# Moving pairwise products from GpSimd to VectorE in a DLRM interaction kernel, with its tile loops written out

## The chip, the cores and the metric

The kernel runs on one core of a Trainium2 chip. The metric is device time in microseconds (us); less is better. Five engines work side by side and meet only at semaphores: TensorE (PE in the profile, with PEld for its weight loads), VectorE (DVE), ScalarE (ACT), GpSimd (POOL) and SyncE (SP), which here only starts DMAs.

## The reference

The reference is a small recommendation model. For 1024 samples it looks up 16 rows of 256 numbers in 16 tables, forms all pairwise products of the 16 features, contracts them with 16 weight vectors, applies a bias and ReLU and sums over the 256 columns. Two more layers of the same kind use the sums of the layer before in place of one factor. The three sums and 16 dense numbers go through a three-layer tower.

```python
e = jnp.stack([tbl_0[ids[:, 0]], ..., tbl_15[ids[:, 15]]], axis=1)     # (1024, 16, 256)
xk = x                                                                  # x = e
for i in range(3):
    z = jnp.einsum('bfe,bge->bfge', x, xk).reshape(B_, 256, E_)
    z = jnp.einsum('bcl,oc->bol', jnp.swapaxes(z, 1, 2), Ws[i]) + bs[i][None, :, None]
    z = jnp.sum(jax.nn.relu(z), axis=-1)                                # (1024, 16)
    outs.append(z)
    xk = jnp.broadcast_to(z[:, :, None], (B_, F_, E_))
h = jnp.concatenate([*outs, dense_ctx], axis=1)
h = jnp.maximum(h @ W_top1 + b_top1, 0.0)
h = jnp.maximum(h @ W_top2 + b_top2, 0.0)
y = h @ W_top3
```

Inputs and outputs are 32-bit floats.

## The kernel before

The 1024 samples are eight tiles of 128, t = 0 to 7. The 16 features of a tile are eight pairs, and pair j is step j of the tile.

The way of one step is this. GpSimd gathers the two feature rows by an indirect DMA each (line 328). TensorE turns them into a PSUM bank (`turn`, line 796), of which there are four, so that a bank is used by step j and again by step j + 4. ScalarE copies the bank to `xt` in SBUF (line 430). Then the new pair is multiplied with the features of all earlier pairs, the "other features", 2j of them. This work is divided between two engines by a table: GpSimd takes the first `POOL_G[..][j]` other features (`multiply`, lines 343 and 346), VectorE the rest (lines 655 and 658). One other feature is 512 numbers in each partition (two new features by 256 columns). Products lie in a ring of slots, and the slots of step 7 are those of steps 3 to 5 again.

TensorE contracts the products in seven rounds per tile (`product_round`, line 822). Round 0 needs step 3, round 1 step 4, round 2 step 5, rounds 3 and 4 step 6, rounds 5 and 6 step 7; each waits for both engines' products of that step. Step 7 of either engine may overwrite its slots only after round 2 of the same tile.

Layer 0 of tile t - 1 is finished inside tile t. After round 2 of tile t TensorE folds the sums of tile t - 1 (`fold_z0`), ScalarE copies them to `h` (line 471), and VectorE may then start the first of four instructions that scale layers 1 and 2 (`scale_layer`, line 704); ScalarE sums what they write (`sum_layer`, line 488). The first scale, called the z0 scale below, stands in VectorE's order behind step 6 of tile t. VectorE's order in a tile is: a scale, steps 1, 2, 3, a scale, step 4, a scale, step 5, step 6, the z0 scale, and step 7 in two halves. The scale that stands between step 3 and step 4 is called the step-4 scale below; it waits for sums that ScalarE makes after TensorE has been through rounds 3, 4 and 5, the squares and two turns. The last tile has some of this in another order.

GpSimd's order in a tile is fixed too: steps 2 to 7 of products, then the products within each pair (`multiply_odd`, line 355); between them it issues the gathers for the tile after. The table that says which:

```python
GATHERED_AT = [[], [], [0], [1, 2], [3], [4], [], [5, 6, 7]]
```

Tiles 0, 1, 2 and 7 are written out in the program, tiles 3 to 6 are a loop of two passes with two tiles each, on every engine (`over_tiles`). `POOL_G` has a row for even and one for odd tiles; tile 0 has no products on GpSimd; the last tile has a row of its own.

Of the kernel before, what the change touches and what calls it, by code (L numbers as in the profile page):

```python
# [17 lines left out]
TILES = B // P  # L18
# [34 lines left out]


POOL_G_FIRST = [0] * STEPS
POOL_G = [[0, 0, 1, 1, 2, 2, 3, 2], [0, 0, 1, 1, 2, 2, 2, 2]]
POOL_G_LAST = [0, 1, 2, 3, 3, 4, 4, 4]

GATHERED_AT = [[], [], [0], [1, 2], [3], [4], [], [5, 6, 7]]

# [1 line left out]
N_DVE = STEPS  # L62
N_POOL = sum(g > 0 for g in POOL_G[0])

# [14 lines left out]
def pool_features(t, parity):  # L79

    if isinstance(t, int) and t in (0, TILES - 1):
        return POOL_G_LAST if t else POOL_G_FIRST
    return POOL_G[parity]


def pool_count(t, j):

    if isinstance(t, int) and t == 0:
        return 0
    g = POOL_G_LAST if isinstance(t, int) and t == TILES - 1 else POOL_G[0]  # L90
    return N_POOL * (t - 1) + sum(n > 0 for n in g[:j + 1])
# [17 lines left out]
def build(nc, dense_ctx, ids, tables, W_top1, b_top1, W_top2, b_top2, W_top3, Ws, bs, out):  # L109
    with ExitStack() as ctx:  # L110
# [98 lines left out]

        def over_tiles(eng, tile):  # L210

            for t in range(3):
                tile(t, t % 2)
            with eng.Fori(0, (TILES - 4) // 2) as pair:
                tile(2 * pair + 3, 1)
                tile(2 * pair + 4, 0)
            tile(TILES - 1, (TILES - 1) % 2)

        def loads(t, parity):

# [61 lines left out]
        @block.sync  # L282
        def _(sp):
            sp.dma_start(idx[:, 0, :], ids_t[0]).then_inc(idx_loaded[0], 16)
            sp.dma_start(idx[:, 1, :], ids_t[1]).then_inc(idx_loaded[1], 16)
            sp.dma_start(w_rows[:, :], Ws.rearrange("l o e -> (l o) e")).then_inc(weights_loaded, 16)
            sp.dma_start(vec_rows[0:4, :], b_top1.rearrange("(c p) -> c p", p=P)).then_inc(weights_loaded, 16)
            sp.dma_start(vec_rows[4:6, :], b_top2.rearrange("(c p) -> c p", p=P)).then_inc(weights_loaded, 16)
            sp.dma_start(vec_rows[6:8, :], W_top3.rearrange("(c p) o -> c (p o)", p=P)).then_inc(weights_loaded, 16)
            sp.dma_start(bias_all[:, :], bs.rearrange("l o -> (l o)").partition_broadcast(P)).then_inc(weights_loaded, 16)  # L290
            sp.dma_start(w1[:, :], W_top1).then_inc(weights_loaded, 16)
            sp.dma_start(w2[:, :, :], W_top2.rearrange("(c p) n -> p c n", p=P)).then_inc(weights_loaded, 16)
            sp.dma_start(h[:, 0, LAYERS * F:H_IN], ctx_t[0]).then_inc(ctx_loaded[0], 16)
            sp.dma_start(h[:, 1, LAYERS * F:H_IN], ctx_t[1]).then_inc(ctx_loaded[1], 16)

            def load_idx(t, parity):

                sp.wait_ge(turned, STEPS * (t - 1))
                sp.dma_start(idx[:, parity, :], ids_t[t]).then_inc(idx_loaded[parity], 16)

            def load_ctx(t, parity):

                sp.wait_ge(h_turned, t - 1)
                sp.dma_start(h[:, parity, LAYERS * F:H_IN], ctx_t[t]).then_inc(ctx_loaded[parity], 16)

            load_idx(2, 0)
            load_idx(3, 1)
            with sp.Fori(0, TILES // 2 - 2) as pair:
                for parity in range(2):
                    load_idx(2 * pair + 4 + parity, parity)  # L310
                    load_ctx(2 * pair + 2 + parity, parity)
            load_ctx(TILES - 2, 0)
            load_ctx(TILES - 1, 1)
            sp.wait_ge(score_copied, TILES)
            sp.dma_start(out.rearrange("b o -> o b"), score[:, :]).then_inc(out_written, 16)
            sp.wait_ge(out_written, 16)

        @block.gpsimd
        def _(pool):
# [84 lines left out]
            for j in range(STEPS):  # L404
                gather(0, j)
            over_tiles(pool, tile)
            finish(TILES - 1, (TILES - 1) % 2)

        @block.scalar
        def _(act):  # L410
# [197 lines left out]

            act.wait_ge(setup_step, SETUP_STEPS)
            over_tiles(act, tile)  # L610
            finish(TILES - 1, (TILES - 1) % 2)

        @block.vector
        def _(dve):
# [154 lines left out]

            zero = x_ps[0][:, 0, 0:1]  # L770
            over_tiles(dve, tile)
            finish(TILES - 1, (TILES - 1) % 2)

# [264 lines left out]
```

## Time and profile before

| What | Value |
|---|---|
| Time, median of three runs | 328.25 us (328.18 to 329.16) |
| Profiled execution, span from first to last instruction | 327.2 us |
| GpSimd busy | 266.2 us, 81% |
| VectorE busy | 278.8 us, 85% |
| TensorE busy | 250.0 us, 76% |
| ScalarE busy | 226.3 us, 69% |

The profile gives the span of one execution; the time has about 1 us more around it (328.25 less 327.2). Busy time leaves out semaphore and DMA-issuing instructions, and the time that GpSimd takes between two gathers is therefore shown as idle, although nothing else is waited for.

### The profile page before, as it was taken

The numbers are of one execution on the slowest core, as the hardware profiler recorded it, in microseconds if no ns is written. First come the engines' busy times: TensorE is split into PE (matmuls) and PEld (weight loads), VectorE is DVE, ScalarE is ACT, GpSimd is POOL, SyncE is SP. The second block draws the span as 40 slices with busy tenths as digits, with TensorE's granted clock in tenths as the row PEclk, the third lists the DMA queues.
The fourth block names the chain that finished last, engine by engine and source line by source line (L and its number), as shares of the span: only waits on it lengthen the run. The fifth ranks groups of instructions, "written<-read, shape, count | busy, mean of one in ns | idle before, by whom it ended". The sixth has DMA issues, their size and how long they took to land.

```text
span 327.2 us, 5905 instructions
## 1 busy us (share of the span) xinstructions
PE 250.0 (76%) x2107; PEld 115.1 (35%) x2107; DVE 278.8 (85%) x161; ACT 226.3 (69%) x698; POOL 266.2 (81%) x188
## 2 busy tenths in 40 slices
PE   0549897489487898689786977689768888888457
PEld 0423243133232246223532245124432246333355
DVE  0699999589995989979899979989895999797760
ACT  1324534168944976868897897698875986989983
POOL 5777798998889988898889988898889989994220
PEclk9999997999877997989999999799996997999875
DMA  4434312112221032112221032112221030000000
GB/s 116 136 99 113 101 48 81 49 35 56 74 82 49 3 99 81 48 34 63 72 79 50 1 96 81 48 32 65 69 75 48 1 98 1 3 1 2 1 3 1
DMA packets 9304, 17.94 MB, mean 55 GB/s; under 512 B 4553, under 2 KB 5121, under 8 KB 9282
## 3 DMA queue, kind: packets, MB, share of 16 engines
q0 software_dynamic: 6144, 16.79, 17.9%
q1 hardware_dynamic: 3138, 0.87, 1.2%
q8 instruction: 13, 0.21, 0.3%
q14 instruction: 9, 0.07, 0.1%
HBM read 17.64 MB, written 0.00 MB: 54 GB/s over the span
## 4 chain that ended last, share of the span: by engine, by line
POOL 40%; PE 20%; issue 18%; ACT 13%; DVE 6%; DMA 3%; POOLq 0%; ACTq 0%; DVEq 0%
POOL rows L328 18%; POOL prod L346 17%; PE acc L822 13%; ACT y L488 7%; POOL prod L343 3%; DMA rows<-in_tbl,idx 2%; DVE prod L658 2%; DVE prod L655 2%; PE x_ps L796 2%; POOL odd L355 2%; PE x_ps L925 2%; DVE y L704 2%; ACT diag L439 1%; ACT xt L430 1%; ACT relu L449 1%
## 5 line engine op out<-in xcount | busy, mean ns | idle before, releaser
L328 POOL DMA_INDIRECT rows<-in_tbl,idx x128 | 122.3, 955 | 35.6 <-issue 32.2
L655 DVE TENSOR_TENSOR prod<-xt,x_ps 128x1024 f32<-128x1024 f32 (+9 forms) x48 | 147.7, 3123 | 1.5 <-ACT xt L430 1.4
L822 PE MATMUL acc<-prod,w 128*32 128x512 f32 x896 | 119.0, 653 | 37.6 <-POOL prod L346 19.3
L488 ACT ACTIVATE y<-y,bias_all 128x256 f32<-128x256 f32 x232 | 114.6, 502 | 0.3 <-DVE y L704 0.2
L704 DVE TENSOR_TENSOR y<-p_ps,h 128x2048 f32<-128x2048 f32 (+2 forms) x34 | 69.0, 2045 | 25.5 <-ACT h L471 15.9
L346 POOL TENSOR_TENSOR prod<-xt 128x1024 f32<-128x1024 f32 (+2 forms) x30 | 83.1, 2786 | 0.3
L430 ACT COPY xt<-x_ps 128x512 f32<-128x512 f32 x64 | 36.5, 582 | 54.2 <-PE x_ps L796 54.1
L822 PEld LDWEIGHTS acc<-prod,w 128*32 128x32 f32 x896 | 27.4, 115 | 95.6 <-issue 69.3
L796 PE MATMUL x_ps<-ident,rows 128*128 128x128 f32 x256 | 44.6, 309 | 20.2 <-DMA rows<-in_tbl,idx 19.8
L658 DVE TENSOR_TENSOR prod<-xt,x_ps 128x3072 f32<-128x3072 f32 (+2 forms) x16 | 53.0, 3346 | 0.0
L796 PEld LDWEIGHTS x_ps<-ident,rows 128*128 128x128 f32 x256 | 31.5, 157 | 48.3 <-issue 34.4
L488 ACT ACTIVATION_READ_ACCUMULATOR y<-y,bias_all 128x1 f32 x232 | 45.2, 195 | 0.0
L355 POOL TENSOR_TENSOR odd<-xt 128x2048 f32<-128x2048 f32 x8 | 36.8, 4595 | 0.0
L449 ACT ACTIVATE relu<-acc,bias_bank 128x512 f32<-128x512 f32 (+1 forms) x40 | 25.9, 651 | 13.8 <-PE acc L822 13.8
L439 ACT ACTIVATE diag<-xt 128x1024 f32<-128x1024 f32 x32 | 33.8, 1059 | 0.0
L925 PE MATMUL mlp<-hid,w 128*128 128x128 f32 x80 | 12.8, 327 | 7.8 <-ACT hid L502 7.8
L343 POOL TENSOR_TENSOR prod<-xt 128x512 f32<-128x512 f32 x13 | 16.8, 1289 | 0.2
L393 POOL TENSOR_TENSOR y<-p_sb,h 128x1280 f32<-128x1280 f32 x3 | 7.1, 2372 | 10.4 <-ACT y L488 5.2
L471 ACT COPY h<-mlp 128x16 f32<-128x16 f32 x7 | 1.2, 172 | 20.7 <-PE mlp L896 20.7
L822 PE MATMUL acc<-diag,w_half 128*32 128x512 f32 x128 | 15.4, 597 | 0.0
L865 PE MATMUL acc<-xt,w 128*32 128x512 f32 x128 | 15.4, 598 | 0.0
L925 PEld LDWEIGHTS mlp<-hid,w 128*128 128x128 f32 x80 | 11.7, 232 | 10.2 <-ACT hid L502 10.2
(74 smaller groups left out, 147.1 us busy)
## 6 DMA issues: line engine op xcount, KB each, us to landing
rows<-in_tbl,idx POOLq DMA_INDIRECT x128, 2.7
w<-in_W_top SPq DMA_DIRECT2D x1, 512.0 KB
idx<-in_ids SPq DMA_DIRECT2D x8, 8.0 KB, 1.8
w<-in_W_top SPq DMA_DIRECT2D x1, 128.0 KB
h<-in_dense_ctx SPq DMA_DIRECT2D x8, 8.0 KB, 1.7
w_rows<-in_L_rec_Ws SPq DMA_DIRECT2D x1, 48.0 KB
bias_all<-in_L_rec_bs SPq DMA_DIRECT2D x1, 24.0 KB
vec_rows<-in_b_top SPq DMA_DIRECT2D x1, 2.0 KB
```

Source lines behind the costliest of these rows:

```text
L328: pool.indirect_dma_start(out=rows[:, f, :], out_offset=None, in_=tables[f], in_offset=bass.IndirectOffsetOnAxis(ap=idx[:, parity, f:f + 1 ...
L346: pool.tensor_tensor(out_, old_x.unsqueeze(1).to_broadcast([P, 2, n, FE]), new_x.unsqueeze(2).to_broadcast([P, 2, n, FE]), ALU.mult).then_ ...
L355: pool.tensor_tensor(odd[:, :, :], by_pair[:, :, 0, :], by_pair[:, :, 1, :], ALU.mult).then_inc(odd_mult, 1)
L430: act.copy(xt[:, parity, 2 * j:2 * j + 2, :], x_ps[j % XBANKS][:, :, :]).then_inc(copied, 1)
L439: act.activation(diag[:, 4 * q:4 * q + 4, :], xt[:, parity, 4 * q:4 * q + 4, :], ACT.Square).then_inc(squared, 1)
L488: last = act.activation(y[:, half, :, i, :], y[:, half, :, i, :], ACT.Relu, bias=bias_all[:, o:o + 1], accum_out=h[:, parity, o:o + 1])
L655: dve.tensor_tensor(out_, a, b, ALU.mult).then_inc(dve_mult, 1)
L658: dve.tensor_tensor(out_[:, feature, :, :], xt[:, parity, g0:g1, :], b, ALU.mult).then_inc(dve_mult, 1)
L704: dve.tensor_tensor(y[:, half, :, i:i + n, :].rearrange("p c o (i g) -> p c (o i) g", g=F), a.unsqueeze(3).to_broadcast([P, F // 4, n * 4, ...
L796: last = pe.transpose(x_ps[j % XBANKS][:, f, half * P:(half + 1) * P], rows[:, 2 * j + f, half * P:(half + 1) * P], ident[:, :])
L822: last = pe.matmul(acc[ACC_OF_BANK[k]][32 * c:32 * c + 32, 0:cols], weights[:, half, :], groups[c][:, :, half * P:(half + 1) * P], start=( ...
L925: last = pe.matmul(tower(t, m), w2[:, c, m * P:(m + 1) * P], hid1[:, c, :], start=(c == 0), stop=(c == H1 // P - 1))
```

## The change

GpSimd's share of the products is made smaller and more even, and VectorE takes what GpSimd gives up. In even tiles steps 4, 5 and 6 give up one other feature each, in odd tiles steps 4 and 5 one each, in the last tile steps 5, 6 and 7 one each. The work that is computed in all stays the same. The loops over tiles on all engines become straight code.

```diff
-POOL_G = [[0, 0, 1, 1, 2, 2, 3, 2], [0, 0, 1, 1, 2, 2, 2, 2]]
-POOL_G_LAST = [0, 1, 2, 3, 3, 4, 4, 4]
+POOL_G = [[0, 0, 1, 1, 1, 1, 2, 2], [0, 0, 1, 1, 1, 1, 2, 2]]
+POOL_G_LAST = [0, 1, 2, 3, 3, 3, 3, 3]
...
         def over_tiles(eng, tile):
 
-            for t in range(3):
+            for t in range(TILES):
                 tile(t, t % 2)
-            with eng.Fori(0, (TILES - 4) // 2) as pair:
-                tile(2 * pair + 3, 1)
-                tile(2 * pair + 4, 0)
-            tile(TILES - 1, (TILES - 1) % 2)
...
-            with sp.Fori(0, TILES // 2 - 2) as pair:
+            for pair in range(TILES // 2 - 2):
                 for parity in range(2):
                     load_idx(2 * pair + 4 + parity, parity)
                     load_ctx(2 * pair + 2 + parity, parity)
```

## Rows read from the trace of the kernel before

**Rows 1.** The page: busy time, share of the span and instructions of each engine.

```profile
PE 250.0 (76%) x2107; PEld 115.1 (35%) x2107; DVE 278.8 (85%) x161; ACT 226.3 (69%) x698; POOL 266.2 (81%) x188
```

**Rows 2.** Timeline of GpSimd, step 2: start, duration, line, operation, count.

```profile
156.74 1.29 POOL L343 TENSOR_TENSOR prod<-xt 128x512 f32<-128x512 f32 x1
...
193.97 1.30 POOL L343 TENSOR_TENSOR prod<-xt 128x512 f32<-128x512 f32 x1
...
230.16 1.29 POOL L343 TENSOR_TENSOR prod<-xt 128x512 f32<-128x512 f32 x1
```

**Rows 3.** Groups by line and form, GpSimd: busy us, mean ns | idle before <-releasers.

```profile
L328 POOL DMA_INDIRECT rows<-in_tbl,idx x128 | 122.3, 955 | 35.6 <-issue 32.2 <-DMA idx<-in_ids 1.3 <-PE acc L822 0.9
L346 POOL TENSOR_TENSOR prod<-xt 128x1024 f32<-128x1024 f32 x22 | 52.3, 2384 | 0.3
L343 POOL TENSOR_TENSOR prod<-xt 128x512 f32<-128x512 f32 x13 | 16.8, 1289 | 0.2
```

**Rows 4.** Groups by line and form, VectorE.

```profile
L704 DVE TENSOR_TENSOR y<-p_ps,h 128x2048 f32<-128x2048 f32 x27 | 61.7, 2289 | 25.0 <-ACT h L471 15.9 <-ACT y L488 7.3 <-ACT p_sb L479 1.8
L655 DVE TENSOR_TENSOR prod<-xt,x_ps 128x5120 f32<-128x5120 f32 x4 | 21.9, 5480 | 0.0
L655 DVE TENSOR_TENSOR prod<-xt,x_ps 128x4608 f32<-128x4608 f32 x3 | 14.8, 4948 | 0.0
L658 DVE TENSOR_TENSOR prod<-xt,x_ps 128x3584 f32<-128x3584 f32 x2 | 7.7, 3880 | 0.0
```

**Rows 5.** Timeline of tile 4, from GpSimd's step 5 to VectorE's z0 scale.

```profile
171.41 2.38 POOL L346 TENSOR_TENSOR prod<-xt 128x1024 f32<-128x1024 f32 x1
173.84 1.93 PE L822 MATMUL acc<-prod,w 128*32 128x512 f32 x16 [2.26 <-POOL prod L346]
176.43 2.29 DVE L704 TENSOR_TENSOR y<-p_ps,h 128x2048 f32<-128x2048 f32 x1
```

**Rows 6.** Timeline of VectorE, tile 4 to tile 5: z0 scale to z0 scale.

```profile
187.36 5.60 DVE L655 TENSOR_TENSOR prod<-xt,x_ps 128x1024 f32<-128x1024 f32 x3
194.63 2.29 DVE L704 TENSOR_TENSOR y<-p_ps,h 128x2048 f32<-128x2048 f32 x1 [1.66 <-ACT y L488]
...
213.78 2.29 DVE L704 TENSOR_TENSOR y<-p_ps,h 128x2048 f32<-128x2048 f32 x1 [1.68 <-ACT h L471]
```

**Rows 7.** Timeline of tile 1: GpSimd's step 5, round 2, z0 scale.

```profile
61.85 2.35 POOL L346 TENSOR_TENSOR prod<-xt 128x1024 f32<-128x1024 f32 x1
64.31 1.93 PE L822 MATMUL acc<-prod,w 128*32 128x512 f32 x16 [2.21 <-issue]
66.80 2.29 DVE L704 TENSOR_TENSOR y<-p_ps,h 128x2048 f32<-128x2048 f32 x1 [4.82 <-ACT h L471]
```

**Rows 8.** Timeline of tile 2: step 5, round 2, z0 scale, step-4 scale of tile 3.

```profile
98.02 2.37 POOL L346 TENSOR_TENSOR prod<-xt 128x1024 f32<-128x1024 f32 x1
100.49 3.55 PE L822 MATMUL acc<-prod,w 128*32 128x512 f32 x16 [2.23 <-issue]
104.60 2.29 DVE L704 TENSOR_TENSOR y<-p_ps,h 128x2048 f32<-128x2048 f32 x1 [3.84 <-ACT h L471]
122.29 2.29 DVE L704 TENSOR_TENSOR y<-p_ps,h 128x2048 f32<-128x2048 f32 x1 [1.15 <-ACT y L488]
```

**Rows 9.** Timeline of tile 3 to tile 4: round 2, step-4 scale.

```profile
137.71 3.47 PE L822 MATMUL acc<-prod,w 128*32 128x512 f32 x16 [2.27 <-POOL prod L346]
159.54 2.29 DVE L704 TENSOR_TENSOR y<-p_ps,h 128x2048 f32<-128x2048 f32 x1 [0.96 <-ACT y L488]
```

**Rows 10.** Timeline of VectorE, the last tile and the first scale behind it that waits.

```profile
251.49 2.29 DVE L704 TENSOR_TENSOR y<-p_ps,h 128x2048 f32<-128x2048 f32 x1 [3.27 <-ACT h L471]
...
269.00 4.49 DVE L704 TENSOR_TENSOR y<-p_ps,h 128x2048 f32<-128x2048 f32 x2 [0.37 <-ACT y L488]
...
285.66 2.29 DVE L704 TENSOR_TENSOR y<-p_ps,h 128x2048 f32<-128x2048 f32 x1 [1.85 <-ACT p_sb L479]
...
297.24 2.29 DVE L704 TENSOR_TENSOR y<-p_ps,h 128x2048 f32<-128x2048 f32 x1 [1.70 <-ACT y L488]
```

## The prediction

> **What bounds the kernel now.** I read the page first, then the timeline of GpSimd, then that of VectorE, then for VectorE's waits what ended last.
>
> No engine is busy all the time on the page; VectorE leads with 278.8 us, GpSimd follows with 266.2 [rows 1]. The average misleads. GpSimd's idle time lies almost all in front of the gathers, 35.6 us over 128 of them, of which 32.2 wait for nothing that the profile shows [rows 3]: some 0.3 us of issuing per gather, beside 955 ns that the page counts. So GpSimd has no pause from tile 1 to the last, and the period of a tile is what its instructions add up to: 37.23 us for the even tile 4 and 36.19 for the odd tile 5, from step 2 to step 2 [rows 2], a mean of 36.71. The difference of 1.04 is the one other feature that an even tile has more.
>
> VectorE is not full. Its full-size scales waited 25.0 us in all, 15.9 of them for the copy of layer 0's sums to `h` [rows 4]. The reader is to follow one such wait back. In tile 4 GpSimd's step 5 ends at 171.41 + 2.38 = 173.79. Round 2 on TensorE starts at 173.84, after a wait that the profile puts down to that product, and the z0 scale starts at 176.43 [rows 5]. In tile 1 VectorE had nothing to do for 4.82 us, GpSimd's step 5 ended at 64.20, round 2 came at 64.31, the z0 scale at 66.80 [rows 7]; tile 2 repeats it with 3.84 us [rows 8]. That round's wait is called "issue" there, but it ends 0.1 us behind GpSimd's product in both, so it is the same wait. So GpSimd sets the pace, and the place where VectorE feels it is step 5, through round 2.
>
> The second thing that VectorE waits for is at the step-4 scale: 1.66 us in tile 5 [rows 6], 1.15 and 0.96 in tiles 3 and 4 [rows 8, 9]. Behind it stands a chain that starts with round 2 too: rounds 3 to 5 on TensorE, then the sums on ScalarE. From round 2 to the step-4 scale it took 194.63 - 173.84 = 20.79 us in tile 4 [rows 5, 6], 21.80 in tile 2 and 21.83 in tile 3 [rows 8, 9].
>
> **The change, part by part.** *GpSimd.* One other feature costs it 2384 - 1289 = 1095 ns [rows 3]. An even tile loses three, an odd one two, so both come to 37.23 - 3.29 = 33.94 and 36.19 - 2.19 = 34.00 us. Steps 4 and 5, the two ahead of the round that matters, lose one each in every tile 1 to 6.
>
> *VectorE.* One other feature costs it 5480 - 4948 = 532 ns, the same as from the 3584 to the 4608 form halved (534) [rows 4]; no new form appears, since these three sizes are steps 4, 5 and 6 of the new tile. Added: 15 features in tiles 1 to 6 and 3 in the last tile, 18 x 0.533 = 9.6 us of work. A tile without waits is 213.78 - 176.43 = 37.35 in tile 5, less its two waits 1.66 and 1.68 [rows 5, 6], 34.01, plus two features, 35.08; I take 35.0, because two waits less also let two instructions overlap their neighbours (187.36 + 5.60 shows three products in less time than their forms add up to; some 0.08 each). So VectorE, at 35.0, becomes the longer engine, ahead of GpSimd's 34.0 and below today's 36.71.
>
> The rate of the products could suffer where both engines work. GpSimd's step 5 of tile 1 took 2.35 us, most of it beside an idle VectorE, the one of tile 4 took 2.38 beside a busy one [rows 5, 7]: at most 1%, so VectorE's price is taken plain. The Trainium skill (GPSIMD Engine Reference, 1. Specifications) says that the two share their SBUF interfaces and contend where VectorE reads two SBUF inputs; here one input is the PSUM bank, no run shows the other case, and by that rule too the sum stays.
>
> *Does GpSimd still hold anyone up?* Its step 7 must wait for round 2 of the same tile. From there to its step 5 in the next tile is a period less two gathers (2.5) and step 6 (2.38): 34.0 - 4.9 = 29.1 us. Round 2 lasts at most 3.55 [rows 8], so step 5 ends 32.7 us after round 2 began, against 35.0 that VectorE needs. A cover of 2.3 us; nothing queued behind it (products within pairs, gathers, and through the gathers the turns) is late.
>
> *The step-4 scale.* Once VectorE's own step 5 releases round 2, VectorE comes to the step-4 scale after step 6 (5480 ns [rows 4], less the 0.08 of overlap, 5.40) and the stretch from the z0 scale to the end of step 3, 187.36 + 5.60 - 176.43 = 16.53 us [rows 5, 6], 21.9 in all. The chain of TensorE and ScalarE takes 21.8 with round 2 at TensorE's lower clock (3.55 us, against 1.93 at the full clock [rows 5, 8]). That is a tie, with 0.1 us to spare. At the full clock the chain is 21.8 - 1.6 = 20.2, with room of 1.7, part of which goes to the turn of step 2, which then waits for VectorE's step 6.
> TensorE waited 2.23 us before the slow round and 2.26 before the quick one [rows 5, 8], so the wait alone doesn't decide. The Trainium skill (TensorE: Matmul & The Clock Gate, HAM oscillation) says that gaps in TensorE's work let its clock fall, and it speaks against this change, since TensorE will now wait for VectorE ahead of round 2, instead of GpSimd. By that rule every round 2 would be slow, which is the 21.8 case; of the four in the rows two were [rows 5, 7, 8, 9]. The sum would be the same by both, as long as no further round is slow. With one more round of the chain at the lower clock (1.6 us) VectorE waits 1.5.
>
> *The loops.* The chain from round 2 to the step-4 scale took 21.80 us in tile 2, which was written out, and 21.83 from tile 3, in the loop [rows 8, 9]: no gain is visible. A loss can't be read; as an upper bound, code for two more tiles could cost a stall or two of about the length of a gather's 955 ns [rows 3], 2 us. I take nothing.
>
> **The sum**, by the start of the z0 scale:
> Tile 1: GpSimd's step 5 ends 2.19 earlier; 66.80 becomes 64.6, and VectorE, done with step 6 at 61.98 + 1.07, still waits 1.6.
> Tile 2: GpSimd is 4.38 earlier, 104.60 becomes 100.2; VectorE itself would be ready at 64.6 + 35.0 plus the 0.5 that its chain lacks, 100.1. From here VectorE leads.
> Tile 3: 100.2 + 35.0, plus a wait at the step-4 scale: round 2 of tile 2 begins at 96.1, the chain takes 21.8 to 117.9, VectorE is there at 100.2 + 16.5 = 116.7, so 1.2. Start 136.4.
> Tiles 4, 5, 6: 35.0 each, 241.4 (251.49 before [rows 10]).
> Last tile: 285.66 - 251.49 = 34.17, less the waits 0.37 and 1.85 [rows 10], plus 1.07 for steps 5 and 6 and 0.27 for the first half of step 7: 33.3; start 274.7.
> To the scale at 297.24: 11.58, less the wait of 1.70 [rows 10], plus 0.27: 284.8, which is 12.4 us earlier. All that follows hangs on VectorE and ScalarE as before and keeps its length.
> For the tie in tiles 4 to 7 I add one further slow round in all, 1.5. That leaves 10.9.
>
> The profiled span is 327.2; with 1.05 around it, it is the median of 328.25. The prediction is 327.2 - 10.9 + 1.05 = 317.3 us. Check: 25.0 of waits [rows 4], less 9.6 of added work, is 15.4, the most there is to win; 4.5 of waits are left.
>
> **The rivals.**
> *The chain takes over.* One further round at the lower clock in every tile: 23.4 + 13.1 (step-4 scale, step 4, a scale and step 5 [rows 4], less overlaps) = 36.5 per tile. Then round 2 of tile 6 begins at 96.1 + 4 x 36.5 = 242.1, its z0 scale at 247.5, 4 us earlier than now, and the last tile adds about 0.7: 323.6 us. For it: the margin of 0.1. Against: no chain in the rows is longer than 21.83.
> *All waits go.* Full clock in tiles 1 to 3 as well and no stall later: 328.25 - 15.4 = 312.8. Against: tile 1's 1.6 stands on GpSimd's gathers.
> *TensorE's clock makes it slower.* If two more of the chain's rounds run at the lower clock in each tile, the chain is 21.8 + 3.3 = 25.1 and the tile 38.2: from tile 2's gain of 4.4, tiles 3 to 7 lose 1.5 each: 328.25 - 4.4 + 7.5 = 331.4 us. It decides from a chain of 24.5 on, where five tiles lose 4.4. Against: TensorE has a busy stretch right behind round 2.
> *Nothing happens*, because something beside GpSimd's step 5 releases round 2: within 1 us of 328.25. Against it stand the 0.05 to 0.11 us between the two in three tiles [rows 5, 7, 8].
>
> **How the numbers follow.** Forecast 0.66, chain 0.18, all waits gone 0.08, clock 0.05, nothing 0.03. The range goes from 313.5, which leaves out most of the second rival, to 323.8, which takes in the middle of the first and the 2 us for code: about 2 in 10 stay outside. A change below 0.3% (1 us) can't be told from none. Faster 0.92, same 0.03, slower 0.05.
>
> **What would show it.** VectorE's full-size scales should wait some 4 to 7 us in all, not 25.0; waits for `h` should be gone from tile 3 on. GpSimd should show pauses ahead of step 7, waiting for round 2. Z0 scales should stand near 64.6, 100.2, 136.4 and then every 35.0. VectorE's mean time per form should be that of before. Wrong would be: a step-4 scale that waits more than 1 us in every tile, products on VectorE above 533 ns per feature, round 2 that begins later than both engines' step 5, or gaps that start on several engines at once at a tile's border.

## The result, and the profile after

The changed kernel takes 315.76 us (313.89 to 316.38, four runs) against 328.23 for the kernel before (328.18 to 329.16, four runs): a ratio of 0.9594, 95% interval 0.957 to 0.9619. The profiled execution took 315.8 us, with a span of 314.0 against 327.2. From here on, line numbers of the changed kernel are four lower than before's: the scale is L700, VectorE's products are L651 and L654, GpSimd's L339 and L342, the rounds L818.

The page after shows the span, then busy time per engine as in [rows 1].

```profile
span 314.0 us, 5638 instructions
PE 239.4 (76%) x2107; PEld 111.4 (35%) x2107; DVE 287.5 (92%) x161; ACT 226.4 (72%) x698; POOL 247.1 (79%) x188
DVE  0699999979999999999999999999999999998770
PEclk9999998999979999999999999999999999996957
```

VectorE, the busier engine on the page before too, has 8.7 us more to do; GpSimd lost 19.1. The third line is VectorE's busy share in slices: nearly full, where before its average hid waits. The fourth is the granted clock of TensorE.

The groups by line and form after answer to [rows 3, 4].

```profile
L700 DVE TENSOR_TENSOR y<-p_ps,h 128x2048 f32<-128x2048 f32 x27 | 61.6, 2283 | 2.4 <-ACT h L467 1.8 <-ACT y L484 0.5
L651 DVE TENSOR_TENSOR prod<-xt,x_ps 128x5120 f32<-128x5120 f32 x7 | 38.3, 5477 | 0.0
L651 DVE TENSOR_TENSOR prod<-xt,x_ps 128x4608 f32<-128x4608 f32 x7 | 34.6, 4942 | 0.0
L651 DVE TENSOR_TENSOR prod<-xt,x_ps 128x3584 f32<-128x3584 f32 x7 | 27.1, 3875 | 0.0
L339 POOL TENSOR_TENSOR prod<-xt 128x512 f32<-128x512 f32 x25 | 32.3, 1290 | 0.4
L342 POOL TENSOR_TENSOR prod<-xt 128x1024 f32<-128x1024 f32 x13 | 30.9, 2400 | 0.1
```

The full-size scales wait 2.4 us in all, not 25.0: 22.6 us less waiting, less 8.7 us of added work and a closing part that is 0.8 us longer, leaves 13.1, and the span fell by 13.2 (the closing part runs from the scale behind the last tile, shown next, to the end of the span). None of the forms shown became slower by more than 0.7%: VectorE's 5120 form takes 5477 ns where it took 5480, GpSimd's 1024 form 2400 where it took 2384.

The timeline of VectorE after shows the z0 scales of tiles 1, 2, 3, 4, 6 and of the last tile, and the scale behind the last tile. They answer to 66.80, 104.60, 251.49 and 297.24 [rows 7, 8, 10].

```profile
64.72 2.29 DVE L700 TENSOR_TENSOR y<-p_ps,h 128x2048 f32<-128x2048 f32 x1 [1.80 <-ACT h L467]
...
100.21 2.28 DVE L700 TENSOR_TENSOR y<-p_ps,h 128x2048 f32<-128x2048 f32 x1
...
135.12 2.28 DVE L700 TENSOR_TENSOR y<-p_ps,h 128x2048 f32<-128x2048 f32 x1
...
170.03 2.28 DVE L700 TENSOR_TENSOR y<-p_ps,h 128x2048 f32<-128x2048 f32 x1
...
239.85 2.28 DVE L700 TENSOR_TENSOR y<-p_ps,h 128x2048 f32<-128x2048 f32 x1
...
272.95 2.28 DVE L700 TENSOR_TENSOR y<-p_ps,h 128x2048 f32<-128x2048 f32 x1
...
283.20 3.15 DVE L700 TENSOR_TENSOR y<-p_ps,h 128x2048 f32<-128x2048 f32 x2
```

From 100.21 to 239.85 they stand 34.91 us apart and none of them waits: 2.1 us are won at tile 1, 4.4 at tile 2, 11.6 at tile 6, 14.0 at the end of the products. A window over these tiles (columns: us, busy time and instructions of PE, PEld, DVE, ACT, POOL, granted clock, DMA share, GB/s) says it in one row:

```profile
100.00:240.00 140.00, 113.08 (x1064) 51.24 (x1052) 140.00 (x50) 118.22 (x376) 123.06 (x95) 1.00 0.22 62
```

VectorE is busy in 140.00 of 140.00 us. The timeline of TensorE shows round 2 of tiles 2, 3 and 6; before, GpSimd released that round in tiles 1 to 4 [rows 5, 7, 8, 9].

```profile
96.30 1.92 PE L818 MATMUL acc<-prod,w 128*32 128x512 f32 x16 [1.14 <-issue]
...
130.35 1.92 PE L818 MATMUL acc<-prod,w 128*32 128x512 f32 x16 [1.15 <-DVE prod L651]
...
234.58 1.92 PE L818 MATMUL acc<-prod,w 128*32 128x512 f32 x16 [2.82 <-DVE prod L651]
```

The wait is half as long as before at first (1.14 and 1.15 against 2.2 to 2.3), and longer tile by tile. What ends it is read from the two engines' products. First GpSimd's step 5 of the same three tiles, then VectorE's steps 5 and 6, of which step 5 takes 4942 ns:

```profile
94.91 1.28 POOL L339 TENSOR_TENSOR prod<-xt 128x512 f32<-128x512 f32 x1
...
128.96 1.29 POOL L339 TENSOR_TENSOR prod<-xt 128x512 f32<-128x512 f32 x1
...
231.08 1.29 POOL L339 TENSOR_TENSOR prod<-xt 128x512 f32<-128x512 f32 x1
```

```profile
89.95 10.34 DVE L651 TENSOR_TENSOR prod<-xt,x_ps 128x4608 f32<-128x4608 f32 x2
...
124.86 10.34 DVE L651 TENSOR_TENSOR prod<-xt,x_ps 128x4608 f32<-128x4608 f32 x2
...
229.59 10.34 DVE L651 TENSOR_TENSOR prod<-xt,x_ps 128x4608 f32<-128x4608 f32 x2
```

In tile 2 VectorE's step 5 ends at 94.89 and GpSimd's at 96.19, in tile 3 at 129.80 and 130.25: GpSimd still ends last, and round 2 starts 0.1 us behind it (96.30, 130.35), although the profile names VectorE in tile 3. In tile 6 VectorE's ends at 234.53, GpSimd's at 232.37, and round 2 starts at 234.58. So VectorE takes over the release, as forecast, but only from tile 4 on; in tiles 2 and 3 the z0 scale did not wait all the same. The timeline of GpSimd shows its step 2 in two tiles that follow each other:

```profile
115.32 1.30 POOL L339 TENSOR_TENSOR prod<-xt 128x512 f32<-128x512 f32 x1
...
149.36 1.30 POOL L339 TENSOR_TENSOR prod<-xt 128x512 f32<-128x512 f32 x1
```

That is 34.04 us, 0.87 less than VectorE. By that much GpSimd's products gain on VectorE's in each tile: 1.30 us behind at step 5 of tile 2, 2.16 ahead at that of tile 6.

### The profile page after: what moved, and what is told of

It reads as the page before. It is cut to its first block, busy times and chain, and to the rows that moved or that the text cites. A ratio compares the mean times of both kernels' runs of the same rounds, so it can differ in the third digit from the quotient of the medians.

```text
span 314.0 us, 5638 instructions
## 1 busy us (share of the span) xinstructions
PE 239.4 (76%) x2107; PEld 111.4 (35%) x2107; DVE 287.5 (92%) x161; ACT 226.4 (72%) x698; POOL 247.1 (79%) x188
## 4 chain that ended last, share of the span: by engine, by line
DVE 40%; issue 16%; POOL 16%; PE 14%; ACT 9%; DMA 3%; DVEq 0%; POOLq 0%
DVE prod L651 20%; POOL rows L324 11%; DVE y L700 10%; DVE prod L654 9%; PE acc L818 7%; ACT y L484 6%; DMA rows<-in_tbl,idx 3%; POOL prod L339 2%; POOL odd L351 2%; PE x_ps L921 2%; PE x_ps L792 2%; DVE y L715 1%; POOL prod L342 1%; PE mlp L885 1%; PE mlp L921 1%
## 5 line engine op out<-in xcount | busy, mean ns | idle before, releaser
L651 DVE TENSOR_TENSOR prod<-xt,x_ps 128x1024 f32<-128x1024 f32 (+10 forms) x48 | 156.7, 3310 | 1.7 <-ACT xt L426 1.7
L818 PE MATMUL acc<-prod,w 128*32 128x512 f32 x896 | 112.1, 619 | 27.0 <-DVE prod L651 8.0
L700 DVE TENSOR_TENSOR y<-p_ps,h 128x2048 f32<-128x2048 f32 (+2 forms) x34 | 68.9, 2040 | 2.9 <-ACT h L467 1.8
L792 PE MATMUL x_ps<-ident,rows 128*128 128x128 f32 x256 | 42.8, 300 | 24.5 <-DMA rows<-in_tbl,idx 18.7
L818 PEld LDWEIGHTS acc<-prod,w 128*32 128x32 f32 x896 | 27.5, 112 | 81.0 <-issue 70.5
L654 DVE TENSOR_TENSOR prod<-xt,x_ps 128x3072 f32<-128x3072 f32 (+2 forms) x16 | 53.5, 3376 | 0.0
L792 PEld LDWEIGHTS x_ps<-ident,rows 128*128 128x128 f32 x256 | 30.2, 152 | 52.7 <-issue 38.4
L342 POOL TENSOR_TENSOR prod<-xt 128x1024 f32<-128x1024 f32 (+1 forms) x18 | 48.0, 2699 | 0.1
L484 ACT ACTIVATION_READ_ACCUMULATOR y<-y,bias_all 128x1 f32 x232 | 44.4, 191 | 0.0
L339 POOL TENSOR_TENSOR prod<-xt 128x512 f32<-128x512 f32 x25 | 32.3, 1290 | 0.4
L921 PE MATMUL mlp<-hid,w 128*128 128x128 f32 x80 | 10.3, 281 | 8.6 <-ACT hid L498 8.6
L818 PE MATMUL acc<-diag,w_half 128*32 128x512 f32 x128 | 15.4, 597 | 0.0
L921 PE MATMUL x_ps<-hid,w 128*128 128x128 f32 x48 | 9.9, 390 | 5.5 <-ACT hid L498 5.5
L921 PEld LDWEIGHTS mlp<-hid,w 128*128 128x128 f32 x80 | 9.3, 191 | 11.0 <-ACT hid L498 11.0
```

Source lines behind the costliest of these rows:

```text
L339: pool.tensor_tensor(out_[:, :, 0, :], old_x.to_broadcast([P, 2, FE]), new_x, ALU.mult).then_inc(pool_mult, 1)
L342: pool.tensor_tensor(out_, old_x.unsqueeze(1).to_broadcast([P, 2, n, FE]), new_x.unsqueeze(2).to_broadcast([P, 2, n, FE]), ALU.mult).then_ ...
L484: last = act.activation(y[:, half, :, i, :], y[:, half, :, i, :], ACT.Relu, bias=bias_all[:, o:o + 1], accum_out=h[:, parity, o:o + 1])
L651: dve.tensor_tensor(out_, a, b, ALU.mult).then_inc(dve_mult, 1)
L654: dve.tensor_tensor(out_[:, feature, :, :], xt[:, parity, g0:g1, :], b, ALU.mult).then_inc(dve_mult, 1)
L700: dve.tensor_tensor(y[:, half, :, i:i + n, :].rearrange("p c o (i g) -> p c (o i) g", g=F), a.unsqueeze(3).to_broadcast([P, F // 4, n * 4, ...
```

## The experiments

Theory A is that of the prediction, as the result leaves it: before, GpSimd's period set the pace, now VectorE's does; after the first tiles only the sum of GpSimd's features in a tile counts; the loops bring nothing. Each expectation says what its rivals hold. All edits are to the changed kernel.

**The two parts of the change, one at a time.** First the loops written out, with the old table:

```diff
-POOL_G = [[0, 0, 1, 1, 1, 1, 2, 2], [0, 0, 1, 1, 1, 1, 2, 2]]
-POOL_G_LAST = [0, 1, 2, 3, 3, 3, 3, 3]
+POOL_G = [[0, 0, 1, 1, 2, 2, 3, 2], [0, 0, 1, 1, 2, 2, 2, 2]]
+POOL_G_LAST = [0, 1, 2, 3, 3, 4, 4, 4]
```

> The loops are written out, and the table of products is the one of before. Theory A, in which the whole gain comes from the table: the time of before, 328.2 us within 1, and VectorE's full-size scales wait some 25 us as before. Rival B, in which straight code brings a part, because the loop's branches and register waits cost something on the way of the work: 324 us or less, with the tiles 3 to 6 shorter than the 36.7 us of before.

Measured: 328.3 us (327.48 to 329.16, ten runs) against 328.81 for before, ratio 0.9994 (0.9975 to 1.0012), span 327.0. Its group of full-size scales:

```profile
L700 DVE TENSOR_TENSOR y<-p_ps,h 128x2048 f32<-128x2048 f32 x27 | 61.7, 2288 | 23.9 <-ACT h L467 13.4 <-ACT y L484 8.1 <-ACT p_sb L475 2.4
```

23.9 us of waits are left, nearly the 25.0 of [rows 4]. Straight code brings or costs nothing that these runs can show (less than 0.3%). Then the new table, with the loops of before:

```diff
-            for t in range(TILES):
+            for t in range(3):
                 tile(t, t % 2)
+            with eng.Fori(0, (TILES - 4) // 2) as pair:
+                tile(2 * pair + 3, 1)
+                tile(2 * pair + 4, 0)
+            tile(TILES - 1, (TILES - 1) % 2)
...
-            for pair in range(TILES // 2 - 2):
+            with sp.Fori(0, TILES // 2 - 2) as pair:
```

> The new table with the loops of before. Theory A: the time of the changed kernel, 315.8 us within 1, z0 scales 34.9 us apart. Rival B: slower than the changed kernel by what the straight code brings, 318 us or more.

Measured: 315.87 us (314.02 to 316.47), ratio 0.9593 (0.9551 to 0.9635). The table gives the whole gain. This profile (line numbers of before) also holds, once, the stall for which the prediction kept 1.5 us:

```profile
199.74 3.64 PE L822 MATMUL acc<-prod,w 128*32 128x512 f32 x16 [2.95 <-DVE prod L655]
...
204.79 2.29 PE L865 MATMUL acc<-xt,w 128*32 128x512 f32 x16
...
222.47 2.29 DVE L704 TENSOR_TENSOR y<-p_ps,h 128x2048 f32<-128x2048 f32 x1 [1.13 <-ACT y L488]
```

The windows around it and of round 2 alone, columns as above:

```profile
195.00:223.00 28.00, 23.46 (x179) 8.63 (x171) 26.87 (x10) 21.78 (x71) 24.85 (x19) 0.88 0.20 56
199.74:203.38 3.64, 3.64 (x17) 0.72 (x17) 3.64 (x1) 0.06 (x1) 3.62 (x3) 0.50 0.26 72
```

Round 2 took 3.64 us instead of 1.92: its granted clock was 0.50, the lower of TensorE's two levels (1.2 of 2.4 GHz). The matmuls of `xt` behind it (L865) were slow in part too, 2.29 us against 1.92 in the first profile. The chain from round 2 to the step-4 scale took 22.73 us (222.47 - 199.74), and VectorE waited 1.13.

**Is it the place in the tile that counts?** The same eight features per tile, but with two in steps 4 and 5, as before, and fewer in steps 6 and 7:

```diff
-POOL_G = [[0, 0, 1, 1, 1, 1, 2, 2], [0, 0, 1, 1, 1, 1, 2, 2]]
+POOL_G = [[0, 0, 1, 1, 2, 2, 1, 1], [0, 0, 1, 1, 2, 2, 1, 1]]
```

> Tiles 1 to 6 keep GpSimd's sum of 8 other features, but what it gives up is taken from steps 6 and 7 (shares 1,1,2,2,1,1 in steps 2 to 7), behind the step that releases round 2; steps 4 and 5 stay as before. Theory A in the form that only GpSimd's sum per tile matters: GpSimd's period is 34.0 us again, VectorE's 35.0, and only the first tile's saving ahead of round 2 is lost. Z0 scale of tile 1 at 66.8 as before, of tile 2 at about 101.9, then every 35.0: 317.5 us. Rival C, in which steps 4 and 5 themselves have to be shorter for round 2 to come in time: VectorE goes on waiting for the copy to h in each tile, at least 2 us each, 324 us or more.

Measured: 318.41 us (317.28 to 319.46), ratio 0.97 (0.9657 to 0.9742), 0.9 above the 317.5 of theory A and far from the 324 of its rival. The z0 scales stand at 66.66, 101.61, 136.52, 171.43, 206.34 and 241.25, from tile 2 on still 34.91 apart. The only long wait is that of tile 1:

```profile
66.66 2.29 DVE L700 TENSOR_TENSOR y<-p_ps,h 128x2048 f32<-128x2048 f32 x1 [4.39 <-ACT h L467]
```

So products of GpSimd that stand ahead of round 2, in steps 4 and 5, cost once, at the start, and then no more. The rival by which they cost in each tile falls.

**Does VectorE set the pace, and what does a feature cost it?** GpSimd gives up one more feature per tile:

```diff
-POOL_G = [[0, 0, 1, 1, 1, 1, 2, 2], [0, 0, 1, 1, 1, 1, 2, 2]]
+POOL_G = [[0, 0, 1, 1, 1, 1, 1, 2], [0, 0, 1, 1, 1, 1, 1, 2]]
```

> As the changed kernel, but GpSimd gives up one more other feature, in step 6 of tiles 1 to 6 (sum 7). Theory A says that VectorE now sets the pace: each tile becomes 0.53 us longer, 6 x 0.53 = 3.2, 319.0 us, z0 scales 35.45 us apart, and GpSimd pauses ahead of step 7. Rival D, in which GpSimd or the chain of TensorE and ScalarE still sets the pace: no slower than 315.8, or slower by other than 3.2.

Measured: 319.41 us (318.0 to 319.78), ratio 0.9709 (0.9672 to 0.9747). The z0 scales stand 35.44 apart (101.02, 136.46, 171.90): 0.53 us more per tile, the price of a feature on VectorE; six tiles make the 3.2 that were expected, and the time is 3.5 above that of the table alone, run beside it. Here GpSimd does pause for TensorE's rounds, ahead of its step 7:

```profile
198.33 2.36 POOL L342 TENSOR_TENSOR prod<-xt 128x1024 f32<-128x1024 f32 x1 [0.88 <-PE acc L818]
...
233.77 2.36 POOL L342 TENSOR_TENSOR prod<-xt 128x1024 f32<-128x1024 f32 x1 [0.61 <-PE acc L818]
```

**The other side of the crossover.** Nine features on GpSimd in all tiles 1 to 6:

```diff
-POOL_G = [[0, 0, 1, 1, 1, 1, 2, 2], [0, 0, 1, 1, 1, 1, 2, 2]]
+POOL_G = [[0, 0, 1, 1, 1, 1, 2, 3], [0, 0, 1, 1, 1, 1, 2, 3]]
```

> The changed kernel with one other feature more on GpSimd in step 7 of all tiles 1 to 6 (sum 9). Theory A: GpSimd's period is 35.1 us, VectorE's 34.4, so GpSimd falls behind by 0.7 us per tile; VectorE's z0 scales run 34.4 us apart until GpSimd's lead is used up, and the last tile starts 6.6 us later on GpSimd, whose step 5 then holds round 2 and the z0 scale up: VectorE waits some 4 us there, 319 us. Rival I, in which the best point is simply the one where VectorE has least to do: 314 us or less.

Measured: 317.95 us (316.41 to 319.51), ratio 0.9674 (0.9638 to 0.971), slower than eight by 2 to 3 us, where 319 was expected. The waits of the full-size scales come back:

```profile
L700 DVE TENSOR_TENSOR y<-p_ps,h 128x2048 f32<-128x2048 f32 x27 | 61.7, 2287 | 7.9 <-ACT y L484 4.8 <-ACT h L467 1.6 <-ACT p_sb L475 1.4
```

The longest of those for `y`, at the step-4 scale of tile 3, and ahead of it GpSimd's step 5 and TensorE's round 2 of tile 2:

```profile
95.85 1.30 POOL L339 TENSOR_TENSOR prod<-xt 128x512 f32<-128x512 f32 x1
...
97.25 1.92 PE L818 MATMUL acc<-prod,w 128*32 128x512 f32 x16 [1.15 <-issue]
...
117.43 2.29 DVE L700 TENSOR_TENSOR y<-p_ps,h 128x2048 f32<-128x2048 f32 x1 [1.29 <-ACT y L484]
```

GpSimd's step 5 ends at 97.15, round 2 starts 0.1 us behind it, and the scale follows 20.18 us behind round 2; so GpSimd sets the pace again, as theory A has it. The z0 scales of tiles 2 to 6 stand 35.26 us apart on average, where GpSimd's period was expected at 35.1. The size was about right, the place wrong: 4.8 of the 7.9 us are waits for `y`, nearly all at the step-4 scale (1.02 in tile 2, then 1.29, 1.09, 0.19, 0.64 and 0.40), and the last z0 scale waits 1.45 and not 4. With this table a round 2 that comes late is felt mostly at the end of the chain that starts with it. Between eight and nine stands nine in the even tiles alone:

```diff
-POOL_G = [[0, 0, 1, 1, 1, 1, 2, 2], [0, 0, 1, 1, 1, 1, 2, 2]]
+POOL_G = [[0, 0, 1, 1, 1, 1, 2, 3], [0, 0, 1, 1, 1, 1, 2, 2]]
```

> The changed kernel with one other feature more on GpSimd in step 7 of the even tiles 2, 4 and 6 (sum 9 there). Theory A: VectorE's even tiles take 34.4 us instead of 34.9 and three of them save 1.6 us up to the last tile, where GpSimd comes 3.3 us later than now and its step 5 holds round 2 and the z0 scale up by some 0.6: 314.8 us. Rival F, in which GpSimd's mean period (34.6) already sets the pace again: 316 us or more, with waits for the copy to h in tiles 3 to 6.

Measured: 314.13 us (313.09 to 315.09), ratio 0.9557 (0.9531 to 0.9583); its time overlaps with that of the changed kernel beside it on the chip (next). What VectorE saves in the even tiles is lost again in the last one, where its z0 scale stands at 273.56, behind the 272.92 of the control, and waits 1.46 us. So the crossover lies between eight and nine features; where between, these runs do not tell.

**How far do executions of one kernel differ?** The changed kernel once more, unaltered, on the same chip as the version just told and the next two:

> The changed kernel again, as the mark for the runs beside it: 315.8 us within 0.6.

Measured: 315.05 us (313.81 to 315.41, five runs), ratio 0.9588 (0.9566 to 0.9609). The profiled span is 312.0, 2.0 us shorter than that of the first profile, though the scale behind the last tile starts at 283.16, as it does there (283.20). All of the difference lies behind it. The windows of the closing part, first of the changed kernel's first profile, then of the control:

```profile
283.20:314.00 30.80, 18.18 (x124) 14.62 (x120) 17.59 (x46) 21.46 (x83) 7.11 (x3) 0.72 0.00 1
```

```profile
283.20:312.00 28.80, 17.21 (x140) 13.69 (x136) 17.46 (x46) 22.32 (x86) 7.12 (x3) 0.82 0.00 1
```

The mean granted clock is 0.72 in the one and 0.82 in the other. In the timeline of TensorE one sees which work pays, again in the same order:

```profile
286.50 1.09 PE L872 MATMUL p_ps<-ident,pt 128*128 128x128 f32 x4 [3.11 <-DVE y L700]
287.52 2.35 PE L885 MATMUL mlp<-relu,fold 128*32 128x128 f32 x36
289.80 2.66 PE L921 MATMUL x_ps<-hid,w 128*128 128x128 f32 x16
```

```profile
286.46 0.63 PE L872 MATMUL p_ps<-ident,pt 128*128 128x128 f32 x4 [2.08 <-DVE y L700]
287.02 1.29 PE L885 MATMUL mlp<-relu,fold 128*32 128x128 f32 x36
288.24 2.05 PE L921 MATMUL x_ps<-hid,w 128*128 128x128 f32 x16
```

These three take 6.10 us in the one and 3.97 in the other, 2.13 more for the same work, which covers the whole difference between the two spans. The windows over them show the granted clock:

```profile
286.50:292.50 6.00, 6.00 (x59) 5.15 (x59) 2.77 (x13) 4.53 (x20) 0.00 (x0) 0.62 0.00 1
```

```profile
286.46:290.30 3.84, 3.84 (x58) 3.48 (x58) 2.69 (x13) 3.84 (x16) 0.00 (x0) 1.00 0.00 2
```

In the control they ran at 2.4 GHz throughout (1.00), in the first profile for the most part at 1.2 (0.62). Ahead of them TensorE had waited 2.08 us in the control and 3.11 in the first profile.

**Is the wait's place in TensorE's order the cause?** TensorE waits there for VectorE's scale ahead of the turns (`turn_pt`), with the sums of layer 0 (`sum_z0`) queued behind. In this version the sums go first:

```diff
-                turn_pt(t)
                 sum_z0(t)
+                turn_pt(t)
```

> The changed kernel with one pair of steps in TensorE's closing part swapped: the sum over layer 0 of the last tile (sum_z0) stands ahead of the turn of its projections (turn_pt), which waits for a scale on VectorE. Nothing else is changed. Theory G, in which the 2.1 us by which the closing part before the last tile's first scale grew (from 7.5 to 9.6 us) comes from TensorE waiting 3.1 us in that turn, with the sum behind it at the lower clock: the copy to h comes some 2.5 us earlier, 313.3 us. Rival H, in which that stretch hangs on VectorE or ScalarE instead: 315.8 us.

Measured: 313.88 us (313.42 to 315.45, six runs), ratio 0.9566 (0.954 to 0.9592). The timeline of VectorE, the scale behind the last tile and the last tile's first scale:

```profile
283.09 3.16 DVE L700 TENSOR_TENSOR y<-p_ps,h 128x2048 f32<-128x2048 f32 x2
...
290.13 1.23 DVE L700 TENSOR_TENSOR y<-p_ps,h 128x1024 f32<-128x1024 f32 x1 [0.39 <-ACT p_sb L475]
```

From scale to scale it takes 7.04 us, against 9.63 in the changed kernel's first profile (283.20 to 292.83), but 7.50 in the control (283.16 to 290.66) and 7.51 before (297.24 to 304.75). So the order gives some 0.46 us; the other 2.1 were the clock's. The theory that the order had cost all of it falls, and against the control the gain in time is not settled (the runs overlap).

**The last tile by itself.** Its row of the table goes back to that of before, 21 features on GpSimd instead of 18:

```diff
-POOL_G_LAST = [0, 1, 2, 3, 3, 3, 3, 3]
+POOL_G_LAST = [0, 1, 2, 3, 3, 4, 4, 4]
```

> The changed kernel with the last tile's shares of before (1,2,3,3,4,4,4). Theory A, in which VectorE sets the pace through the last tile too and GpSimd has time there because it gathers nothing: VectorE saves three other features, 1.6 us, and the time is 314.2. Rival E, in which GpSimd's products of the last tile, 3.3 us longer, end last (through round 2 or through the products within pairs): 315.8 or more, and a wait for GpSimd in front of the last rounds on TensorE.

Measured: 312.99 us (312.03 to 314.43, six runs), ratio 0.9536 (0.9512 to 0.956), 1.2 below what was expected, which started from 315.8, and 2.1 below the control. The z0 scale of the last tile stands at 271.38 instead of the control's 272.92. Of these 1.54 us, 0.20 were there before the last tile (its neighbour, the z0 scale of tile 6, stands at 239.61 instead of 239.81); the other 1.34 are the features of steps 5 and 6 and half of that of step 7, at 0.53 each. By the scale behind the last tile (281.36 against 283.16) all three are saved, 1.60. One wait for GpSimd is left in that tile, 0.26 us:

```profile
270.64 1.92 PE L818 MATMUL acc<-prod,w 128*32 128x512 f32 x16 [0.26 <-POOL prod L342]
```

The last tile has no gathers to issue, so GpSimd has time in it; this part of the change took work from an engine that had room and gave it to the one that had none. Both edits together, this one and the order of the sums:

```diff
-POOL_G_LAST = [0, 1, 2, 3, 3, 3, 3, 3]
+POOL_G_LAST = [0, 1, 2, 3, 3, 4, 4, 4]
...
-                turn_pt(t)
                 sum_z0(t)
+                turn_pt(t)
```

> The changed kernel with the last tile's shares of before and with the sum over the last tile's layer 0 ahead of the turn of its projections, both at once. If the two are independent: 0.5 us less than with the shares alone (313.0), 312.5 us; the swap is worth that much where TensorE's clock is at its full level in the closing part, and 2 us more where it is not. Rival: no difference to 313.0.

Measured: 312.32 us (311.69 to 314.11, six runs) against 328.69 for before, ratio 0.9518 (0.9493 to 0.9544): faster than both kernels. That it beats the last row alone (312.99) is not shown, since the runs overlap.

## Why the prediction was right, and where its sizes were off

The direction, the mechanism and the time (317.3 forecast, 315.76 measured, inside the range) were right.

- *GpSimd set the pace, through step 5 and round 2.* Right. With the new table the waits for `h` are gone from tile 2 on; with the old one, and the loops written out, they stay. Of "from here VectorE leads", said of tile 2, the period is right; the release of round 2 passed to VectorE in tile 4.
- *GpSimd's period of 33.94 and 34.00.* Measured 34.04.
- *VectorE's 533 ns per feature and 35.0 per tile.* Measured 34.91 per tile; the form with seven features on GpSimd gave 0.53 per feature and tile.
- *No contention.* Right within 0.7%, with one input of VectorE's products in PSUM. (The two products that the prediction set side by side, 2.35 and 2.38 us, differ by 1.3% and not by "at most 1%", which changes nothing in the sum.) The Trainium skill (GPSIMD Engine Reference, 1. Specifications) puts contention where VectorE reads two SBUF inputs, which no product here does, so no run shows that case.
- *Loops at nothing.* Right: 0.9994.
- *A cover of 2.3 us for GpSimd, and pauses ahead of its step 7.* The pauses did not come, so the cover was not drawn on: GpSimd gains 0.87 us per tile on VectorE, and the tiles end before it has caught up with round 2. With seven features it gains more, and the pauses are there.
- *The step-4 scale.* Here the sum was mis-sized, in two terms. For the first, the prediction took round 2 of tile 2 at TensorE's lower clock (3.55 us) and so a wait of 1.2 in tile 3. In the profile after, TensorE waits only 1.14 us ahead of that round (2.23 before), the round takes 1.92, and the scale does not wait; it took 1.92 in the profile with the table alone and in the control too. The second, 1.5 for one more slow round, did not come either: in the profile after, the clock is 1.00 over tiles 3 to 6. A slow round 2 by itself costs next to nothing: in the control it took 3.28 us in tile 5 and 3.39 in tile 6, and the scales behind started 0.05 us late and not late at all. That is the forecast tie of 21.9 and 21.8. The reading by which every round 2 would be slow fails: of the six in tiles 1 to 6 none was in the first profile and two were in the control. Only in the profile with the table alone, where such a round took 3.64 us and the matmuls behind it were slow too, did VectorE wait, once, 1.13. So the one price that was seen, 1.13, was about right, and such cases were rarer than the sum had them; the full-size scales waited 2.4 us in all, not the 4 to 7 that were forecast.
- *"All that follows keeps its length."* 29.96 us before, 30.80 in the first profile after, 28.84 in the control: the two executions of the changed kernel differ by TensorE's clock there, so the term was off by -1.1 to +0.8 with no change to its work.
- *1.05 us around the span.* It is 1.75 to 1.93 in each run whose span is known (315.8 less 314.0; a run of before with the span 327.2 took 328.99). The prediction set the profiled span of one execution beside the median of others.

The account: by the prediction's terms the scale behind the last tile should start at 284.8 + 1.5 = 286.3; it started at 283.20. Of these 3.1 us, 1.2 and 1.5 are the two waits that did not come, the rest is the period of 34.91 instead of 35.0. Back came 0.84 in the closing part and 0.75 around the span: -3.1 + 0.84 + 0.75 = -1.5, which is 315.8 instead of 317.3. That half of the first miss was taken back by the other two is chance: in the control, whose closing part was short, the profiled execution took 313.81, which is 3.5 below the forecast.

The rival in which all waits go (312.8) came near in tiles 3 to 6, where none is left; the wait of tile 1 stood, as it said against itself. Of the rival in which the chain takes over, one instance was seen in one profile, not one per tile. That TensorE's clock made the gain, and not the table's shares, is spoken against by the control: two of its rounds 2 were slow (four of six before), and its scale behind the last tile still started at 283.16.

## What to carry to other kernels

A split of work between two engines is priced by each engine's whole period, with everything else that it does (here the issuing of gathers), and the best split is where the periods cross: here between eight and nine features, since one costs GpSimd 1.1 us and VectorE 0.53. In the one other placement that was run, the steps in which the work stands counted only until the pipeline was full, so the sum is to be varied first and the place second. An iteration with other duties, such as a last tile without gathers, wants a split of its own.

## What the runs showed that was not expected

- The length of TensorE's wait does not settle what its clock does next. Ahead of round 2 of tile 6 TensorE waited 2.82 us both in the first profile and in the control, which is the same kernel; the round took 1.92 us in the one and 3.39 in the other. What decides between them is not shown. The rounds 2 shown behind waits of 1.14 and 1.15 us took 1.92. The control's row, to set beside that of the first profile (234.58):

```profile
234.55 3.39 PE L818 MATMUL acc<-prod,w 128*32 128x512 f32 x16 [2.82 <-DVE prod L651]
```

- Executions of the same kernel differ by up to 2.5 us (313.89 to 316.38). Between the two that were profiled, 2.0 us came from three stretches of matmuls in the closing part, which nothing else covers. So an edit worth 0.5 us, such as the order of the sums, cannot be told from none by six runs.
